# Sum of h1 and x moved to the FFNs' outputs, no GpSimd drain at two block ends, and the scan's transposed y copied out of PSUM by ScalarE

## What was changed

Three things. (1) The two blocks before the FFN block end without the drain of GpSimd. (2) In the scan, the copy of the transposed y from PSUM to SBUF goes from VectorE (between the scores) to ScalarE (after the fourth and the sixth exponential). (3) GpSimd no longer adds x to h1 during the norm; the first FFN's output is added to h1 read from h1_dram, and at the second FFN's output GpSimd adds x, loaded again, to what was read from s_dram, ahead of VectorE's addition. With the sum gone, the loads of the third and fourth weight groups wait for the units alone, and the queue of SyncE carries no x_own loads and s_dram stores in the norm.

```diff
--- before.py
+++ after.py
@@ -278,7 +278,7 @@
     BK = [PS[:, :], P1[:, 0:512], P1[:, 512:1024]]
     EB = {22: (0, 1, 2), 25: (3, 4, 5), 28: (6, 7)}
 
-    with nc.Block() as block:
+    with nc.Block(no_gpsimd_drain=True) as block:
         @block.sync
         def _(e):
             for L in range(48):
@@ -1041,7 +1041,7 @@
     IO = [cv("F_io0", OFF["c_dtb"], [128, DM], F32), cv("F_io1", unit4k(48), [128, DM], F32)]
     assert OFF["c_dtb"] + 4096 <= OFF["R_S"] and unit4k(49) <= 208600
     h1g = cv("F_h1g", unit4k(40), [128, 4 * DM], F32)
-    xpt = [cv(f"F_xp{p}", unit4k(44 + p), [128, DM], F32) for p in range(2)]
+    xin = [cv(f"F_xin{p}", unit4k(p), [128, DM], F32) for p in range(2)]
     hnb = [cv(f"F_hn{p}", unit4k(46) + p * 2048, [128, DM], BF16) for p in range(2)]
     hnT = [cv(f"F_hnT{p}", unit4k(47) + p * 2048, [128, DM], BF16) for p in range(2)]
     f_w0 = [sem(f"f_w0{j}") for j in range(4)]
@@ -1250,14 +1250,6 @@
                         e.tensor_tensor(Hst[:, ts(a, 1024)], Hst[:, ts(a, 1024)], pair[a],
                                         ALU.add).then_inc(s_hh, 1)
 
-                    def yt_out(a):
-                        e.wait_ge(s_yt, 2 * c + a + 1)
-                        if c and a == 0:
-                            e.wait_ge(s_oh, c)
-                        if c and a == 1:
-                            e.wait_ge(s_o, c)
-                        e.tensor_copy(ynT[:, ts(a, 1024)], PT[:, :]).then_inc(s_ye, 1)
-
                     def tail():
                         q = (c - 1) % 2
                         e.wait_ge(s_o, c)
@@ -1280,8 +1272,6 @@
                         h_add(0)
                     if nxt:
                         score(2)
-                    if live:
-                        yt_out(0)
                     if nxt:
                         score(3)
                     if live and nxt:
@@ -1291,8 +1281,6 @@
                         score(5)
                     if po:
                         tail()
-                    if live:
-                        yt_out(1)
                     if nxt:
                         score(6)
                         score(7)
@@ -1338,6 +1326,15 @@
                                          AF.Exp).then_inc(s_ex, 1)
                         if j == 3 and c >= 1:
                             x_norm(c - 1)
+
+                    def yt_out(a):
+                        if live:
+                            e.wait_ge(s_yt, 2 * c + a + 1)
+                            if c and a == 0:
+                                e.wait_ge(s_oh, c)
+                            if c and a == 1:
+                                e.wait_ge(s_o, c)
+                            e.activation(ynT[:, ts(a, 1024)], PT[:, :], AF.Copy).then_inc(s_ye, 1)
 
                     def h_cast(a):
                         if live and nxt:
@@ -1366,10 +1363,12 @@
                         e.activation(x_tok[q][:, :], y3[:, :], AF.Square,
                                      accum_out=ssq[:, q:q + 1]).then_inc(s_sq, 1)
                     ex(3)
+                    yt_out(0)
                     h_cast(0)
                     ex(4)
                     h_cast(1)
                     ex(5)
+                    yt_out(1)
                     ex(6)
                     if live:
                         e.wait_ge(s_sq, c + 1)
@@ -1411,9 +1410,9 @@
     f_x1 = [sem(f"f_x1{j}") for j in range(NG)]
     f_g, f_u, f_si, f_dn, f_rel = sem("f_g"), sem("f_u"), sem("f_si"), sem("f_dn"), sem("f_rel")
     f_ld, f_st = [sem("f_ld0"), sem("f_ld1")], [sem("f_st0"), sem("f_st1")]
-    h_h1, h_x, h_ss = sem("h_h1"), [sem("h_x0"), sem("h_x1")], [sem("h_ss0"), sem("h_ss1")]
+    h_h1, f_lx, f_ad = sem("h_h1"), [sem("f_lx0"), sem("f_lx1")], sem("f_ad")
     h_sq, h_r, h_hn, h_tr, h_ev = sem("h_sq"), sem("h_r"), sem("h_hn"), sem("h_tr"), sem("h_ev")
-    h_add, h_to = sem("h_add"), [sem("h_to0"), sem("h_to1")]
+    h_to = [sem("h_to0"), sem("h_to1")]
 
     with nc.Block() as block:
         @block.gpsimd
@@ -1430,21 +1429,11 @@
             for q in range(2):
                 e.wait_ge(s_st[q], 16 * (NCH // 2))
             group(0, 1, 1, 0, w_g2, w_u2, INTER2)
-            for i in range(NTIL):
-
-                p = i % 2
-                if i % 4 == 0:
-                    e.wait_ge(h_h1, 16 * (i // 4 + 1))
-                e.wait_ge(h_x[p], 16 * (i // 2 + 1))
-                e.tensor_tensor(xpt[p][:, :], xpt[p][:, :], h1g[:, ts(i % 4, DM)],
-                                ALU.add).then_inc(h_add, 1)
-                g = 2 + i // 4
-                if i % 4 == 3 and g < 4:
-                    e.wait_ge(f_u, 16 * (g - 1))
-                    group(0, g, g % 2, 0, w_g2, w_u2, INTER2)
+            for g in (2, 3):
+                e.wait_ge(f_u, 16 * (g - 1))
+                group(0, g, g % 2, 0, w_g2, w_u2, INTER2)
 
             for p in range(2):
-                e.wait_ge(h_ss[p], 16 * (NTIL // 2))
                 e.wait_ge(h_to[p], 16 * (NTIL // 2))
             e.wait_ge(h_hn, NTIL)
             for q in range(2):
@@ -1476,6 +1465,11 @@
             e.dma_start(bass.AP(WR[1], 5 * DM, [[8192, 64], [1, DM]]),
                         bass.AP(w_d1.tensor, 21 * 128 * DM, [[DM, 64], [1, DM]])
                         ).then_inc(f_wt, 16)
+            for i in range(NTIL):
+                p = i % 2
+                e.wait_ge(f_ld[p], 16 * (8 + i // 2 + 1))
+                e.wait_ge(f_lx[p], 16 * (i // 2 + 1))
+                e.tensor_tensor(IO[p][:, :], IO[p][:, :], xin[p][:, :], ALU.add).then_inc(f_ad, 1)
             e.wait_ge(f_wt, 48)
 
         @block.sync
@@ -1484,30 +1478,15 @@
             for q in range(2):
                 e.wait_ge(s_st[q], 16 * (NCH // 2))
             e.wait_ge(f_u, 4)
-            for i in range(NTIL + 2):
-                p = i % 2
-                if i < NTIL:
-                    if i % 4 == 0:
-                        if i:
-                            e.wait_ge(h_hn, i)
-                            e.wait_ge(h_add, i)
-                        e.dma_start(h1g[:, :], bass.AP(h1_dram.tensor, i * 128 * DM,
-                                                       [[DM, 128], [128 * DM, 4], [1, DM]])
-                                    ).then_inc(h_h1, 16)
-                    if i >= 2:
-                        e.wait_ge(h_add, i - 1)
-                        e.dma_start(s_dram[ts(i - 2), :], xpt[p][:, :]).then_inc(h_ss[p], 16)
-                        e.wait_ge(h_ss[p], 16 * (i // 2))
-                    e.dma_start(xpt[p][:, :], x_own[ts(i), :]).then_inc(h_x[p], 16)
-                else:
-                    e.wait_ge(h_add, i - 1)
-                    e.dma_start(s_dram[ts(i - 2), :], xpt[p][:, :]).then_inc(h_ss[p], 16)
-                if i >= 2:
-                    j = i - 2
-                    e.wait_ge(h_ev, j + 1)
-                    e.dma_start(hnT_dram[:, ts(j, DM)], hnT[p][:, :]).then_inc(h_to[p], 16)
+            for i in range(NTIL):
+                if i % 4 == 0:
+                    if i:
+                        e.wait_ge(h_hn, i)
+                    e.dma_start(h1g[:, :], bass.AP(h1_dram.tensor, i * 128 * DM,
+                                                   [[DM, 128], [128 * DM, 4], [1, DM]])).then_inc(h_h1, 16)
+                e.wait_ge(h_ev, i + 1)
+                e.dma_start(hnT_dram[:, ts(i, DM)], hnT[i % 2][:, :]).then_inc(h_to[i % 2], 16)
             for p in range(2):
-                e.wait_ge(h_ss[p], 16 * (NTIL // 2))
                 e.wait_ge(h_to[p], 16 * (NTIL // 2))
             for n in range(2):
                 dst = s_dram if n == 0 else out
@@ -1516,7 +1495,13 @@
                     if i < NTIL:
                         if n * NTIL + i >= 2:
                             e.wait_ge(f_st[p], 16 * (8 * n + i // 2))
-                        e.dma_start(IO[p][:, :], s_dram[ts(i), :]).then_inc(f_ld[p], 16)
+                        e.dma_start(IO[p][:, :], (h1_dram, s_dram)[n][ts(i), :]).then_inc(f_ld[p], 16)
+                        if n == 1:
+                            if i == 0:
+                                e.wait_ge(f_u, NU2 + NU1)
+                            if i >= 2:
+                                e.wait_ge(f_ad, i - 1)
+                            e.dma_start(xin[p][:, :], x_own[ts(i), :]).then_inc(f_lx[p], 16)
                     if n == 0 and i in (0, 1, 2, 3):
                         if i == 0:
                             e.wait_ge(f_u, NU2)
@@ -1660,7 +1645,10 @@
                     p = i % 2
                     u = U0[n] + nk * NG + i
                     e.wait_ge(f_dn, NTIL * n + i + 1)
-                    e.wait_ge(f_ld[p], 16 * (8 * n + i // 2 + 1))
+                    if n == 0:
+                        e.wait_ge(f_ld[p], 16 * (i // 2 + 1))
+                    else:
+                        e.wait_ge(f_ad, i + 1)
                     e.scalar_tensor_tensor(IO[p][:, :], pairs[u % 3],
                                            SCL * SCL if n == 0 else 1.0, IO[p][:, :], ALU.mult,
```

## The program it belongs to

```python
def rmsnorm(x, w): return x * rsqrt(mean(x * x, -1) + 1e-6) * w
def attn_ref(hidden, ...):                    # Mamba-2 block: 1024 wide, 32 heads of 64, state 128
    h = rmsnorm(hidden, norm_w)
    z, xBC, dt = split(h @ in_proj_w.T)
    xBC = silu(causal_conv4(xBC) + conv_b); x, Bm, Cm = split(xBC)
    dt = softplus(dt + dt_bias); dA = exp(-dt * exp(A_log))
    state = state * dA + dt * B * x           # a scan over the tokens
    y = state @ C + D * x
    h = rmsnorm(y * silu(z), ssm_norm_w) @ out_proj_w.T
    h1 = hidden + h
    g = rmsnorm(h1, post_norm_w)
    return h1 + (silu(g @ gate_w.T) * (g @ up_w.T)) @ down_w.T        # 2752 wide
def ffn_ref(x, ...):                          # integer weights / 127, 3072 wide
    return (silu(x @ wg.T) * (x @ wu.T)) @ wd.T

xn = layernorm(x)
out = x + attn_ref(xn, ...) + ffn_ref(xn, ...)
```

## Where the time went without the edit

| what | us |
|---|---|
| time, median of 3 runs | 1957.97 (1953.92 to 1958.61) |
| the profiled execution: its own time, span of the slowest core | 1951.05, 1949.5 |
| spans of the 8 cores | 1926.8 to 1949.5 |
| busy: TensorE, VectorE, ScalarE, GpSimd | 1720.8 (88%), 852.1, 614.1, 389.5 |
| scan, chunks 1 to 15 (604 to 900 us): TensorE idle until ScalarE's exponentials; until tail | 31.1 (42 times); 7.5 (13 times) |
| from the last store of the scan (issued 910.37, taking 0.32) to the first FFN matmul (925.18): TensorE idle until the barrier | 16.4 |
| first FFN, TensorE idle until weights: third group, fifth group | 7.7, 39.7 |
| one unit of the first FFN (16 matmuls); one down tile of the second | 3.45; 9.7 |

### Profiler output for the unedited kernel

The page is one execution under the profiler, slowest core; times in us unless marked ns, Lnnn a source line. Parts: engine busy times, 40 slices in busy tenths (PEclk is TensorE's granted clock), DMA queues, the critical chain, the costliest instruction groups (busy, mean ns, idle before and its releaser), DMA issues.

```text
span 1949.5 us, 25477 instructions; the slowest of 8 cores (1926.8 to 1949.5 us)
## 1 busy us (share of the span) xinstructions
PE 1720.8 (88%) x9522; PEld 823.8 (42%) x9522; DVE 852.1 (44%) x980; ACT 614.1 (32%) x819; POOL 389.5 (20%) x254
## 2 busy tenths in 40 slices
PE   2579888999877888885998992999999999999999
PEld 1235554444434444442443441444444444444443
DVE  5388866799427888883133330121111111121111
ACT  2234773676345655652132330110000111111000
POOL 3640672330223433431101230000000000000000
PEclk9789999999898999998998995999999999999999
DMA  7723330221462222127617769027236621112332
GB/s 162 147 65 109 97 116 17 44 43 66 141 204 89 77 78 89 67 88 151 157 43 184 195 204 163 3 41 216 98 108 122 115 44 15 30 17 41 108 108 97
DMA packets 94289, 192.95 MB, mean 99 GB/s; under 512 B 19822, under 2 KB 49774, under 8 KB 92954
## 3 DMA queue, kind: packets, MB, share of 16 engines
q1 hardware_dynamic: 41514, 134.58, 20.6%
q0 software_dynamic: 50784, 56.49, 18.1%
q10 hardware_dynamic: 1872, 0.27, 0.1%
HBM read 185.21 MB, written 51.12 MB: 121 GB/s over the span
## 4 chain that ended last, share of the span: by engine, by line
PE 48%; DMA 4%; POOL 0%; DVE 0%; issue 0%; SPq 0%; DVEq 0%; POOLq 0%
PE P L1564 31%; PE P L1586 16%; DMA F_w<-w_u 3%; PE PS L1538 0%; DMA F_xp<-x_own 0%; DMA s_dram<-F_xp 0%; POOL F_xp L1439 0%; DMA hnT_dram<-F_hnT 0%; POOL F_w L1425 0%; DVE F_hnT L1640 0%; POOL F_wd L1451 0%; DVE F_io L1664 0%; DVE F_h L1657 0%; SPq L1508 0%; DVEq L1656 0%
## 5 line engine op out<-in xcount | busy, mean ns | idle before, releaser
L1564 PE MATMUL P<-F_x,F_w 128*128 128x512 bf16 (+1 forms) x2944 | 646.7, 382 | 63.8 <-DMA F_w<-w_u 47.4
L1564 PEld LDWEIGHTS P<-F_x,F_w 128*128 128x128 bf16 (+1 forms) x2944 | 289.1, 99 | 414.1 <-issue 77.8
L1657 DVE TENSOR_TENSOR F_h<-F_h,P 128x512 bf16<-128x512 bf16 (+1 forms) x184 | 126.5, 687 | 553.0 <-PE P L1564 519.6
L1618 ACT ACTIVATE F_h<-P 128x512 bf16<-128x512 f32 (+1 forms) x184 | 109.7, 596 | 685.7 <-PE P L1564 685.7
L1586 PE MATMUL P<-F_wd,F_h 128*128 128x512 bf16 x1024 | 226.4, 379 | 0.0
L1664 DVE SCALAR_TENSOR_TENSOR F_io<-P,F_io 128x1024 f32<-128x1024 f32 x32 | 39.2, 1225 | 282.9 <-PE P L1586 282.9
L1586 PEld LDWEIGHTS P<-F_wd,F_h 128*128 128x128 bf16 x1024 | 98.9, 98 | 123.8 <-issue 6.8
L1167 PE MATMUL P<-wout,s_ynT 128*128 128x512 bf16 x512 | 127.6, 379 | 8.9 <-DVE s_xn L1266 8.9
L667 DVE SCALAR_TENSOR_TENSOR acc<-xbc,c_convw,acc 128x1024 bf16<-128x1024 bf16 x108 | 130.7, 1280 | 0.0
L262 DVE TENSOR_TENSOR s_E<-s_E,s_G 128x512 bf16<-128x512 bf16 x128 | 115.3, 920 | 30.4 <-ACT s_E L1337 28.5
L453 PE MATMUL P<-u_pre,Wx 128*128 128x512 bf16 x512 | 120.4, 393 | 0.0
(11 more groups left out here) (201 smaller groups left out, 1778.5 us busy)
## 6 DMA issues: line engine op xcount, KB each, us to landing
stg<-x_own SPq DMA_DIRECT2D x32, 512.0 KB, 3.8
F_io<-s_dram SPq DMA_DIRECT2D x32, 512.0 KB, 3.7
F_w<-w_g POOLq DMA_DIRECT2D x10, 1024.0 KB, 17.3
F_w<-w_u POOLq DMA_DIRECT2D x10, 1024.0 KB, 24.8
stg<-x_pre SPq DMA_DIRECT2D x16, 512.0 KB, 5.8
Wx<-w_in POOLq DMA_DIRECT2D x8, 1024.0 KB, 11.7
sz_dram<-zst SPq DMA_DIRECT2D x32, 256.0 KB, 2.8
s_ws<-w_out POOLq DMA_DIRECT2D x16, 512.0 KB, 4.9
```

The costliest lines, as they stand in the source:

```text
L1564: mm = e.matmul(pr[0:kw, ts(j, 512)], w[:, o:o + kw], xs, start=(dc == 0), stop=(dc == NDC - 1))
L1618: e.activation(Hh[0:kw, o:o + 512], pairs[u % 3][0:kw, 0:512], AF.Silu, scale=SCL if n == 0 else 1.0).then_inc(f_si, 1)
L1657: e.tensor_tensor(Hh[0:kw, o:o + 512], Hh[0:kw, o:o + 512], pairs[u % 3][0:kw, 512:1024], ALU.mult).then_inc(f_rel, 1)
```

## On the chip

The edit hardly moved the run time (+0.37%).

The changed kernel took 1963.0 us (median, 1962.2 to 1966.0) against 1956.2 us of the kernel before: ratio 1.0037, 95% interval 1.0023 to 1.0050, so about 7 us slower. Four of its eight executions fell into a slower state of the chip (2117 to 2230 us), into which executions of the kernel before fall too, and no comparison in this document uses such an execution. The profiled execution has a time of 1962.79 us and a span of 1961.3 us on its slowest core (1937.4 to 1961.3 us over the cores).

A forecast was written before the change was run, and what follows sets the result against it. TensorE and ScalarE were taken to bound each other in the scan; +21 - 12 - 7.7 - 0.5 = about +1 us, less 1 to 2 us for lighter DMA traffic, gave 1957 us, range 1944 to 1971.

The forecast's parts named there:

- 21 us lost in the scan: Scan: two copies added to ScalarE, VectorE's saving hidden; about 1.4 us in each of 15 chunks, +21 us.
- lighter traffic: Whole kernel: less DMA traffic takes 1 to 2 us off the sum of about +1 us.
- All of the first copy counts, half of the second: Mid-chunk in the scan: first copy, about 1.0 us, counts fully; second half fills 1.04 us of ScalarE idle, adding about 0.45.
- The tail waits for ScalarE's norm factor, so VectorE's saving is hidden: Scan: TensorE waits on the residual tail, which waits for ScalarE's later norm factor, hiding VectorE's two 0.68 us copies.
- The drain waits for the landing weights, 12 us to win: Scan's end: TensorE's 16.4 us stand seems to await first-group FFN weights; without the drain, -12 us, fourth unit at 924.
- The 7.7 us wait goes, the 39.7 us wait stays: FFN: second group's loads no longer hang behind h1 plus x, -7.7 us; 39.7 us wait hangs on last norm tile's store.
- The first block's end gives at most 0.5 us: End of the first block, before the scan: the change there gains at most 0.5 us.

## Afterwards

### Why the prediction was wrong

The forecast was about no change (1957 us against 1956 to 1958 before): 21 us lost in the scan, 12 us won by leaving the drain out, 7.7 us won from a wait for weights, 0.5 at the first block, 1 to 2 for lighter traffic. The kernel took 1963.0 us against 1956.2, inside the range of 1944 to 1971 us, but slower by 0.37% (0.23 to 0.50%), where no change was forecast. The main cause of the loss is the two copies on ScalarE: with them alone the kernel before became 1.39% slower (+27 us, 1.1 to 1.7%), and with them taken back out of the changed kernel it was 0.89% faster than before (-17 us). So the copies ate the whole gain of the two other parts and 7 us more. The step that failed in its mechanism is the scan: the sum took TensorE at full clock throughout, and it had the tail wrong; these two errors nearly cancel. What the total missed comes mostly from the drain, 7 us in place of 12, and from 2 us in the scan.

- **"All of the first copy counts, half of the second": right at each wait.** In each chunk of the scan eight matmuls make exponents (the exponent products), and each needs the PSUM bank that ScalarE's exponential of the one before has read. TensorE's wait ahead of the sixth exponent product rose from 1.10 to 2.01 us, that ahead of the eighth from 0.89 to 1.37 us, together 1.39 us as forecast.
- **"The tail waits for ScalarE's norm factor, so VectorE's saving is hidden": wrong.** The tail is VectorE's addition of the residual, for which TensorE's out_proj waits. The factor that the tail uses was made in the chunk before. The tail waits for its turn behind two scores (3.84 us for both in either kernel), which follow ScalarE's exponentials and so move by the first copy alone. It began 0.49 us after the eighth exponent product before (787.22 against 786.73), and 0.01 us after it with the change (804.25 against 804.24); TensorE's wait of 0.55 us for the tail is gone. So the second copy's 0.48 us only took the place of a wait that stood behind it. A chunk at full clock went from 20.31 to 21.10 us: +0.8 in place of +1.4, 12 us in 15 chunks in place of 21. With TensorE's idle stretches filled by extra matmuls, so that the clock stayed full, the kernel with the copies alone was 0.53% (10 us) slower than before; there a low-clock stretch at the scan's start, which the kernel before has, was gone too.
- **The term that was missing: TensorE's clock.** The sum took each chunk at the clock of the kernel before, 1.00 from 606 to 890 us on all cores. With the longer waits it is 0.93 to 0.96: from the fifth chunk on, TensorE on the slowest core falls to 1.2 GHz in every second chunk, about 1 us after its wait of 2.01 us, and two chunks, one of them with such a fall, take 44.35 us in place of 42.2. That is 2.2 us a time, five to six times, 11 to 13 us. That TensorE's idle time in these waits is the reason was shown by doing more work: 13 matmuls a chunk with no use, laid into the two waits, put the clock back to 1.00 on all cores and shortened the scan from 348.7 to 334.1 us, the kernel by about 17 us (1.39% over the kernel before against 0.53%). The Trainium skill's page "TensorE: Matmul & The Clock Gate", section "A second HAM failure mode: psum-queue depth-cycling", says that short idle spells between groups of matmuls, brought about by turns at PSUM banks, can make the clock swing between its two levels, with the cost paid at each fall; the trace agrees, with 0.50 and 1.00 in turn and no single wait above 2.02 us. With 11 us for the falls the forecast of 1957 us would have had a rival near 1968 us, and it named none.
- **Two errors of the scan that nearly cancelled.** 12 us in place of 21 at full clock, and 11 to 13 us of low clock that were not in the sum: the scan became 23.0 us longer (324.7 to 347.7 us), close to the 21 forecast, by a different way. At full clock the copies' 12 us would have stood against 17 us won by the other parts, and the kernel would have been about 5 us faster.
- **"The drain waits for the landing weights, 12 us to win": the mechanism right, the size too large.** In the kernel before the last of those weights landed at 924.2 us (issued at 895.6, 28.6 under way) and the barrier let go at 924.9, and without the drain it let go at 911.2 with the weights still under way. Leaving out the two drains alone made the kernel 0.36% faster (7 us, 4 to 10). TensorE's wait at the barrier on the slowest core fell from 16.4 to 2.7 us, and the first unit came 13.7 us earlier; but the forecast took the weights to land at the same time as before. The slowest of those loads took 37.2 us in place of 28.6, and the fourth unit of the first FFN (16 matmuls make a unit), the first that needs the last of those weights, began at 933.3 us in place of 924, 5 us earlier than before (about 938.3: 925.2, three units of 3.45, and 2.75 for their start at half clock). In the kernel before, the FFN's token tile and the second group's weights were issued only when all of the first group had landed; without the drain they share the DMA engines with it (the second group was issued at 918.8 in place of 925.9). That sharing is the reason was read from the traces and not tried by itself.
- **"The 7.7 us wait goes, the 39.7 us wait stays": right.** These are TensorE's waits for the third group's weights, which the forecast calls the second, and for the fifth's. The first is gone, the other is 39.8 us. With both other parts and without the copies the time was 0.9911 of that before, with the missing drains alone 0.9964, so the sum at the outputs is worth about 10 us (5 to 15) against 9 forecast (7.7, and 1 to 2 for lighter traffic). The FFNs from their first to their last unit say the same, as means of the cores: 859.4 us before, 867.6 with the missing drains alone, 858.1 with the sum at the outputs as well. The added loads and GpSimd's additions ahead of the second FFN's output cost nothing that shows: its down tiles took 155.3 us in both kernels.
- **"The first block's end gives at most 0.5 us": not seen.** The scan began at 581.1 us before, at 581.9 with the missing drains alone and at 582.7 with the whole change, as means of the cores, which differ by up to 12 us within one kernel.

### What to carry to other kernels

Before work is put on an engine that TensorE waits for, add the new wait to the idle time that stands in the same stretch already, and ask whether the clock will hold: here a wait that grew from 1.10 to 2.01 us brought spells at half rate behind it, which no row of the old profile has as a duration. Follow each semaphore of a "hidden" step to the iteration that raises it, or the size of what is hidden comes out wrong. A barrier that waits for transfers can be worth less than its idle time (here 7 us of 13.7) if the transfers are needed soon after it, and what it held back may then compete with them.

### What the runs showed of the hardware

- TensorE's granted clock fell to 0.50 about 1 us after a wait of 2.01 us and stayed there for some 7 us. It did so in every second chunk: the chunks between, of 21.1 us with waits of 2.01 and 1.37 us, ran at 1.00. With waits of 1.10, 0.89 and 0.55 us in a chunk of 20.3 us it did not fall from the third chunk on. Which feature of the idle pattern decides was not tried.
- Matmuls whose results are thrown away made a kernel faster: 13 a chunk, 15 chunks, and the time went from 1.0139 to 1.0053 of the kernel before.
- A copy of 128x1024 bf16 out of PSUM took 1.02 us on ScalarE and 0.68 us on VectorE.
